# Five expert products of the clipped experts' first turn moved into the tail of the first attention

**Profile.** The page is one execution under the profiler, slowest core; times in us unless marked ns, Lnnn a source line. Parts: engine busy times, 40 slices in busy tenths (PEclk is TensorE's granted clock), DMA queues, the critical chain, the costliest instruction groups (busy, mean ns, idle before and its releaser), DMA issues. The chain is left out here.

```text
span 689.1 us, 13635 instructions; the slowest of 8 cores (686.6 to 690.1 us)
## 1 busy us (share of the span) xinstructions
PE 591.3 (86%) x5336; PEld 408.6 (59%) x5336; DVE 442.4 (64%) x1040; ACT 294.1 (43%) x614; POOL 234.4 (34%) x206
## 2 busy tenths in 40 slices
PE   3799999979978999989499987699996698989887
PEld 2676767648767877878355555455553353544444
DVE  6686657736564443636867735666754789788965
ACT  1276766604344335320222333133243584756531
POOL 2323752001021111201323421133236488786640
PEclk9899999968999999999889999699998798999999
DMA  6800120010000000000000000000002332234101
GB/s 203 268 3 20 53 70 3 2 46 2 0 3 2 1 2 2 2 2 1 0 1 0 1 0 0 2 1 0 1 1 80 116 101 94 93 92 119 44 1 30
DMA packets 17374, 25.22 MB, mean 37 GB/s; under 512 B 1904, under 2 KB 13040, under 8 KB 17184
## 3 DMA queue, kind: packets, MB, share of 16 engines
q1 hardware_dynamic: 15472, 23.45, 11.2%
q10 hardware_dynamic: 1840, 0.92, 0.5%
HBM read 20.43 MB, written 3.93 MB: 35 GB/s over the span
## 5 line engine op out<-in xcount | busy, mean ns | idle before, releaser
L2529 POOL TENSOR_TENSOR att_w_fix<-att_miss,att_w 128x512 f32<-128x512 f32 x48 | 65.7, 1383 | 29.2 <-DVE att_w L2486 29.2
L1615 DVE TENSOR_REDUCE att_low<-bank 128x4 f32<-128x1024 f32 x32 | 39.1, 1223 | 29.9 <-PE bank L1884 29.7
L1792 ACT ACTIVATE att_prob<-bank,att_low 128x256 f32<-128x256 f32 x128 | 50.2, 476 | 14.3 <-DVE att_low L1615 11.4
L2205 PE MATMUL bank<-att_q_rows,att_k_rows 72*128 72x256 bf16 x256 | 40.4, 290 | 16.1 <-DVE att_miss L2475 9.7
L2807 POOL TENSOR_TENSOR att_moved<-att_masked,att_low 128x392 f32<-128x392 f32 x16 | 13.5, 842 | 101.9 <-DVE att_low L2738 101.9
L2205 PEld LDWEIGHTS bank<-att_q_rows,att_k_rows 72*128 72x128 bf16 x256 | 22.3, 101 | 37.9 <-issue 14.1
L1878 PE MATMUL bank<-att_k,att_q_heads 64*64 64x256 f32 x512 | 40.2, 389 | 1.4 <-DVE att_q_steps L1573 0.7
L2172 ACT ACTIVATE att_inv<-bank 128x512 f32<-128x512 f32 x64 | 34.8, 598 | 14.2 <-PE bank L2205 14.2
L2343 ACT ACTIVATE att_th<-bank 128x512 f32<-128x512 f32 x24 | 14.3, 597 | 60.4 <-PE bank L2414 53.2
L783 PE MATMUL bank<-wt,ffn_xT 128*128 128x128 f32 x256 | 34.8, 296 | 3.5 <-PEq L185 3.5
L2176 ACT ACTIVATE att_inv<-att_inv 128x512 f32<-128x512 f32 x64 | 37.0, 636 | 0.0
(11 more groups left out here) (417 smaller groups left out, 1379.4 us busy)
## 6 DMA issues: line engine op xcount, KB each, us to landing
att_q_rows<-parts_dram SPq DMA_DIRECT2D x48, 96.0 KB
att_k_rows<-parts_dram SPq DMA_DIRECT2D x48, 96.0 KB
parts_dram<-att_parts SPq DMA_DIRECT2D x7, 384.0 KB, 2.6
att_q_again<-att_q_dram SPq DMA_DIRECT2D x8, 256.0 KB
wqkv<-in_L_attn_w_qkv_dram SPq DMA_DIRECT2D x1, 1536.0 KB, 10.3
const<-in_const_dram SPq DMA_DIRECT2D x1, 588.0 KB, 4.0
wd<-in_L_ffn_Wd_dram SPq DMA_DIRECT2D x1, 576.0 KB, 7.7
ffn_raw_int<-in_ffn_w_dram SPq DMA_DIRECT2D x1, 576.0 KB, 3.8
```

The source lines that it names most:

```text
L1615: dve.tensor_reduce(low[:, u % 2, :], unit_b[u % 2].rearrange("p half two c -> p (half two) c"), AX.X, ALU.max, negate=True).then_inc(low_ ...
L1792: last = act.activation(prob[:, u % 2, two, half, :], unit_b[u % 2][:, half, two, :], ACT.Exp, bias=low[:, u % 2, 2 * half + two:2 * half ...
L2205: last = pe.matmul(banks[e][:, j * S:(j + 1) * S], k_rows[:, kind, 2 * p + e, j * P:(j + 1) * P], q_rows[:, kind, 2 * p + e, :], start=Tru ...
L2529: pool.tensor_tensor(flat(w_fix[:, place % 4]), miss[:, n % 4, :], flat(w[:, n % 6]), ALU.mult).then_inc(w_pool.sem, 1)
```

**Timings so far.**

| | before |
|---|---|
| time, median of 3 runs | 694.8 us (694.4 to 695.3) |
| the profiled execution's own time | 692.74 us |
| its span, slowest core (6) | 690.1 us (686.6 to 690.1 over the cores) |
| its mean granted TensorE clock, die 0 and die 1 | 0.940, 0.936 |
| TensorE matmul, busy | 591.3 us (86%) |
| TensorE weight load, busy | 408.6 us (59%) |
| VectorE, busy | 442.4 us (64%) |
| ScalarE, busy | 294.1 us (43%) |
| GpSimd, busy | 234.4 us (34%) |

**Reference program.**

```python
def _L0_ffn_ref(x, weights, scale, bias):          # the "clipped" product
    w = (weights >= 0.0).astype(x.dtype) * 2.0 - 1.0
    y = jnp.einsum('bsi,oi->bso', x, w)
    return jnp.clip(y * scale + bias, -100.0, 100.0)

def _L1_ffn_ref(x, gate_w, expert_w):              # 8 experts, one chosen for each token
    scores = jnp.einsum('bsh,eh->bse', x, gate_w)
    chosen = jnp.argmax(scores, axis=-1)
    onehot = jax.nn.one_hot(chosen, gate_w.shape[0], dtype=x.dtype)
    expert_out = jnp.einsum('bsh,efh->bsef', x, expert_w)
    return x + jnp.einsum('bsef,bse->bsf', expert_out, onehot)

x = L0_attn_x
x = x + 0.5 * _L0_ffn_ref(_layernorm(x), ...)
x = x + _L0_attn_ref(_layernorm(x), ...)           # att0 in the kernel
x = x + 0.5 * _L0_ffn_ref(_layernorm(x), ...)      # its second half is done in ffn1
x = x + 0.5 * _L1_ffn_ref(_layernorm(x), ...)      # ffn1, clipped=True
x = x + _L1_attn_ref(_layernorm(x), ...)           # att1
...                                                # seven more layers
```

**Patch.**

`ffn1` gets `given=GIVEN`, 5: its first five products are left out there, VectorE's selections don't wait for them, and their waits for later products are lowered by five. `att0` issues these five products in its tail, at five places between its last transposes and after its last output product; the first follows a wait for the last step of the weights' preparation on GpSimd. In the first turn of `ffn1` the folds and the transposes and clipped product of the next tiles are put in another order, and ScalarE's copies likewise.

```diff
--- before.py
+++ after.py
@@ -187,7 +187,7 @@
 
                     att0(nc, g, NB, names[n], True, early, next_late, rest_late, rest_loaded, ins["att0_wqx"])
                 elif n == 3:
-                    ffn1(nc, g, NB, names[n], True, last_late, clipped=True)
+                    ffn1(nc, g, NB, names[n], True, last_late, clipped=True, given=GIVEN)
                 elif n == STAGES[-1]:
                     ffn3(nc, g, NB, names[n], True, (out_dram, stored))
                 elif n == 5:
@@ -773,6 +773,7 @@
 
 
 EXPERT_BANKS = (3, 4, 5, 2, 6, 7, 1)
+GIVEN = 5
 
 
 def expert_product(pe, g, t, e, banks):
@@ -948,8 +949,8 @@
                     if nxt is not None:
                         if clipped:
                             fold_back(0)
+                            half.x_in(act, nxt)
                             fold_back(1)
-                            half.x_in(act, nxt)
                             fold_back(2)
                             fold_back(3)
                         way.x_in(act, use(nxt), nxt)
@@ -992,15 +993,16 @@
                     for e in range(E):
                         product(t, e)
                         if nxt is not None and clipped:
-                            if e in (0, 1):
-                                fold(e)
-                            if e in (5, 6):
-                                fold(e - 3)
-                            if e == 3:
+                            if e == 0:
+                                fold(0)
+                            if e == 5:
                                 turn_next(pe, g, before, misc, half.xT_ps)
-                            if e == 4:
+                                fold(1)
                                 half.product(pe, nxt)
+                            if e == 6:
+                                fold(2)
                             if e == 7:
+                                fold(3)
                                 turn_tokens(pe, g, ln, misc, way.xT_ps, nxt)
                                 way.gates(pe, use(nxt), nxt)
                         elif nxt is not None:
@@ -1990,12 +1992,19 @@
                 scores(0, 0)
                 each_turn(pe, NB, turn)
                 flips(NB * UNITS - 1)
+                pe.wait_ge(rest["pool"].sem, rest["pool"].at(0, 6))
+                expert_product(pe, g, 0, 0, GIVEN)
                 for a in range(2):
                     for e in range(2):
                         weigh_values(NB - 1, a, e)
+                expert_product(pe, g, 0, 1, GIVEN)
                 to_tokens(NB - 1)
+                expert_product(pe, g, 0, 2, GIVEN)
                 to_features(NB - 1)
+                expert_product(pe, g, 0, 3, GIVEN)
                 outputs(NB - 1)
+
+                expert_product(pe, g, 0, 4, GIVEN)
 
 
 def last_items():
```

**Outcome.** Change in run time: -0.56%.

| | before | after |
|---|---|---|
| median of 14 runs each | 693.85 us | 689.95 us |
| ratio, with its 95% interval | | 0.9944 (0.9932 to 0.9956) |
| the profiled execution's own time | 692.74 us | 689.93 us |
| its span, slowest core | 690.1 us (core 6) | 688.1 us (core 5; 680.6 to 688.1 over the cores) |
| mean granted TensorE clock, die 0 and die 1 | 0.940, 0.936 | 0.942, 0.944 |

The kernel is 0.56% faster, 3.9 us (3.1 to 4.7 by the interval). The median before is lower here than the 694.8 us of the first three runs, as 14 runs are in it.

What follows compares the result with a forecast made beforehand. TensorE's order, not its throughput, was taken to set the time. Transposes 4 to 5.4 us earlier, less 2.3 to 2.9 of longer tail, gave 1.1 to 3.1 us gained: 692.5 us, range 690.4 to 694.7 (8 in 10).

Steps and rivals of the forecast that it cites:

- That the tail would grow by 2.3 to 2.9 us: Tail of the first attention: the five products placed there would lengthen it by 2.3 to 2.9 us in sum.
- the forecast's own sum: Transposes 4 to 5.4 us earlier in the stage, less tail growth of 2.3 to 2.9: net 1.1 to 3.1 us gained.
- The three products in the gaps behind the value products: First attention's tail: each 1.06 us, into idle of 0.70, 0.46 and one product-sized gap, costing 0.4, 0.1 and 0.6 us.
- The last one, beside the residual sum: First attention's tail: the last moved product, beside VectorE's residual sum, would cost about 0.6 us.
- The product ahead of the value products: First attention's tail: it would displace 0.83 us of idle at half clock and cost about 0.6 to 1.2 us.
- That order, not throughput, set the time: Stage's first turn: products and folds ahead of transposes and clipped product keep VectorE waiting, 3.29 us before its second selection alone.
- the second normalisation: Stage's first turn, on VectorE: it would end 12.9 us into the stage instead of 17.6.
- The transposes for the next attention: TensorE would reach them 5.4 us earlier from the stage's start at full clock, 4 with a slow start.
- That the clock might again be 0.50 in the stage's first 5.6 us: Start of the experts' stage: at that clock about 1.5 of the 5.4 us gained would be lost, leaving 4.
- The strongest way to the other side: Clock half through the tail: products cost 2.05 us each, tail grows 6 to 7, only 4 come back: 697.3 us.

**Why the forecast had the direction right and the size wrong.**

The forecast was 692.5 us (690.4 to 694.7) from 694.8, a gain of 2.3 us; measured was 689.95 us against 693.85, a gain of 3.9 us, ratio 0.9944 (0.9932 to 0.9956). The time lies just below the range. About 0.95 us of the 2.55 us between forecast and measurement is the base, which was lower over 14 runs than over 3; the rest is a gain that was sized too small.

**The main cause.** The five products are work taken from the start of the experts' stage, for which VectorE waits there, and in the gaps of the first attention's tail they cost little; besides, they keep TensorE's clock full over the stage change. Before, on all 8 cores, the stage began at a granted clock of 0.50 (1.2 GHz) and took 18.6 us up to its gates, the small products that score the experts for the next tiles. With the five products made in the tail and then again in the stage, so that nothing was taken away, the stage began at full clock, took 16.0 us, and the kernel was faster (ratio 0.9955, 0.9927 to 0.9983). With them moved and the old order kept it took 13.5 us (ratio 0.9927, 0.9909 to 0.9945), with the whole change 13.9. So up to the gates 4.7 us are gained at full clock, against 1.1 us of longer tail at like clock. How the 4.7 are shared out depends on which is taken first, for the two overlap: the clock is worth 2.6 us while the products stand in the stage, and the removed work then 2.5, with 0.35 given back by the new order; but with the products gone and the clock slow (all five at one place in the tail) the stage took 14.5 us in the mean, and 15.2 on the core where the slow clock lasted as long into it as before, so that the removed work is worth 3.4 to 4.1 and the clock then only 0.6 to 1.3.

**That the tail would grow by 2.3 to 2.9 us.** This is the step that failed, by size: the tail grew by 1.1 us at like clock (15.8 us to 16.9 from the next-to-last output product to the stage's start). With 1.1 in the place of 2.3 to 2.9 the forecast's own sum gives a gain of 2.9 to 4.3 us, which holds the measured 3.9. The three products in the gaps behind the value products were priced at 1.1 us together and cost 0.4 (from the end of the value products to the last output product 3.24 us before, 3.66 after). The last one, beside the residual sum, cost 0.3 us instead of 0.6, for the idle before the new stage shrank from 2.08 to 1.60 us. The product ahead of the value products was priced at 0.6 to 1.2 us because it ran at half clock; it cost the remaining 0.4. The slow stretch was 6.8 us long with and without it, so work put into it pushed other work out into full clock: the value products took 5.1 to 5.7 us before and 4.2 to 4.7 after on these cores. On cores whose tail ran at full clock the first product cost nothing: there the tail took 12.9 us with the new order alone and 13.7 with the whole change, which is the cost of the other four. And in the mean over the cores the tail did not grow at all (16.35 us before, 15.7 after), since the slow stretch in it was shorter on half of them. A length of 3.4 us was seen only in kernels with the products at five places (on 18 of 38 cores, against none of 24 in the kernel before, the new order alone and the products at one place); whether the cores that had no slow stretch there owe it to the change isn't shown, for the kernel with the new order alone had two of them.

**That order, not throughput, set the time, and that the transposes and the clipped product would come earlier.** Right as to the waits: VectorE's 3.29 us between its first two selections went, and the second normalisation, forecast 12.9 us into the stage, ended at 12.8. The transposes for the next attention were to come 5.4 us earlier at full clock and 4 with a slow start; they came 3.1 us earlier on the slowest core (26.6 us into the stage before, 23.5 after) and 3.8 in the mean over the cores. This was also credited to the new order, and the order has no share in the gain. Put into the kernel before by itself it made the stage up to the gates 0.8 us longer, and the moved products without it took 688.06 us where the whole change took 689.55 on the same chip. With five products gone, the old order already brings the transposes as soon as their input is there (3.4 us into the stage with either order), and it brings the clipped product 0.35 us sooner, since no fold stands ahead of it.

**That the clock might again be 0.50 in the stage's first 5.6 us, at a cost of 1.5 us.** The forecast had this as one of its two cases, with the fuller tail to perhaps spare part of it; it was spared whole on 11 of 16 cores of two profiles with the change. But sparing it was worth somewhat less than forecast in the new order: 0.6 to 1.3 us up to the gates against a stage that starts slow. A slow stretch of 3.4 us, which 5 cores still met, cost 0.8 to 1.1. In the old order it cost more, 1.7 to 3.0 us on 4 of 16 cores, with stretches of 6.8 and 10.2 us. That the filled gaps keep the clock up, and not the larger amount of work, is shown by the kernel with the same five products at one place in the tail: its four gaps (0.87, 0.71, 0.98 and 0.46 us) stayed open, the clock was slow at the stage's start on 8 of 8 cores, and the kernel was slower than before (ratio 1.0034, 1.0016 to 1.0052): its tail had grown by 4.6 us (15.8 to 20.4), and the stage had fallen by some 4 (18.6 to about 14.5).

**What was not foreseen** is the slow stretch behind the gates. In the kernel before it was there on all 8 cores, for 3.4 us; in the new order TensorE waits 1.07 us for VectorE and then 0.68 us for ScalarE, and it grew: from the gates to the first query product of the next attention 10.0 us before, 11.4 to 11.6 us on 7 of 16 cores. The new order alone, with nothing moved, had 11.6 us on 7 of 8 cores. With the old order and the moved products the first wait is gone, and 13 of 16 cores took 8.4 us. That the order does this is shown; that it does it by the 1.07 us wait is argued.

The strongest way to the other side, a tail at half clock throughout, did not come: the tail's slow stretch was over by 144 us on the slowest core, and four of the five products ran at full clock.

**How the parts make the measured gain.** On the slowest core of the two profiles (span 690.1 us before, 688.1 after) the gain is 2.0 us, all of it in this stretch (44.4 to 42.4): 1.1 more in the tail, 4.8 less up to the gates, 1.6 more behind them. In the mean over the cores the stretch fell by 4.5 us (44.9 to 40.5): 0.6 less in the tail, 4.4 less up to the gates, 0.6 more behind them. The measured time, which is that of the slowest core of each run, fell by 3.9 us in one set and by 0.47% (about 3.3 us) in the other, between the two. The slow clock falls differently on each core in each run, and how much of the mean gain reaches the slowest core over many runs stays open. That 4.7 less 1.1 comes near 3.9 is in part luck, for it leaves out the shorter slow stretches of the tail and the longer ones behind the gates.

**What to carry to other kernels.**

Count what idle time at the end of one stage does to the clock at the start of the next: here 3 us of small gaps and 2.1 us at the stage change cost 2.6 us of the stage that followed, and even useless products in the gaps paid for themselves. But don't add such a gain to that of removed work as if each stood alone: once the work had left the stage, a slow start cost it only 0.6 to 1.3 us. Work to be moved belongs into the gaps one piece at a time; put in a block it cost more than it saved. A piece in a gap costs less than its length: four pieces of 1.06 us in and behind 2.1 us of gaps lengthened the tail by 0.7 us. And when work leaves a stage, measure the new order of the rest by itself: here it took back about a third of what the move had brought (ratio 0.9927 without it, 0.9953 with it).

**What the runs showed of the hardware that was not expected.**

The granted clock fell to half without any long idle time: in the tail the longest gaps were 0.83, 0.70, 0.98 and 0.46 us. On the slowest core it fell at 151.7 us, 1.3 us into the 2.08 us of the stage change, with TensorE busy 3.53 of the last 7.10 us; on core 4 it fell at 149.2 us, ahead of the stage change and behind no gap over 0.98 us. In the kernel after, with TensorE busy 6.92 of 8.00 us, it did not fall there on the slowest core. The Trainium skill, TensorE: Matmul & The Clock Gate, section "A second HAM failure mode: psum-queue depth-cycling", tells of another kernel, in bf16, whose TensorE idles briefly but often between groups of matmuls and so swings between its two clock levels. The traces here agree, with the gaps above.

The same instructions met the slow clock on one core and not on another: with the change, 5 of 16 cores still fell to it, 1.8 to 3.0 us into the stage. A filled gap makes the slow clock rarer, it doesn't rule it out. In the kernels with the products at five places none of the 13 cores with 6.8 us of slow clock in the tail met it early in the stage, and 9 of the other 25 did.

Within a slow stretch more work didn't lengthen it: with the tail's slow stretch at 6.8 us in both, five products, of 1.06 us each at full clock, in and behind 3 us of gaps cost 1.1 us in all, and 0.75 us (12.94 to 13.69) where the tail had no slow clock to speak of.
